# Some quadrant sums of a fast matrix product moved to adding DMAs, by other block signs, and kept in DRAM for reuse

## The edit

- The signs of the blocks are chosen so that more sums are sums and not differences, and an adding DMA of GpSimd can make them in place. S4 is made so in all 28 units, T1 and T4 in the eight F2 and the two UQ units. The products' signs are put right when they are evicted: VectorE adds or subtracts them, ScalarE gives them a scale of 1 or -1.
- In F2 and UQ, VectorE makes T3 in place from T2 and reads it from there; before, it wrote T3 to `pb_raw`.
- The T sums of F1 (T1 to T4 of fn, the same for the four F1 units of a batch) are made by the first F1 of a batch alone. ScalarE's queue stores each to DRAM (eight stores of 512 KB), and VectorE waits for a store to land ahead of the low part of the same slot, which there comes after the A sums of its step. The three later F1 units load them into `pb_raw` (eight loads each, on the queue of SyncE).
- In F2, the load of Q0 of the next weights is issued two steps earlier and that of Q1 two steps later. In F1, US and UD the loads for the next unit wait for the adding DMA of S4.
- The group norm's steps are spread over steps 6, 8, 10, 12 of a unit (6, 7, 8 before), and the second norm of batch 1 over three steps (one before).

```diff
-B_AT = {P2: B21, P1: B11, P4: B21, P5: B11, P3: B22}
+B_AT = [{P2: B21, P1: B11, P4: B21, P5: B11, P3: B22}, {P2: B21, P1: B11, P7: B11, P4: B21, P5: B12, P3: B22}]
...
+SIGN = [{P2: 1, P1: 1, P6: 1, P7: -1, P4: -1, P5: -1, P3: 1}, {P2: 1, P1: 1, P6: -1, P7: -1, P4: 1, P5: 1, P3: 1}]
...
+def plus_b(n):
+
+    return int(KINDS[n] in (F2, UQ))
+
+
+def in_place(n):
+
+    return KINDS[n] not in (F1, UK)
+
+
+def stores_t(n):
+
+    return KINDS[n] == F1 and n % UNITS_F == 0
+
+
+def loads_t(n):
+    return KINDS[n] == F1 and n % UNITS_F > 0
+
+
+def differences(n):
+
+    return (P6,) if plus_b(n) else (P6, P7) if in_place(n) else (P6, P7, P4, P5)
+
+
+
+def a_sums(n):
+
+    return ([] if weights(n) else ["S1_0", "S1_1"]) + ["S2_0", "S2_1", "S3_0", "S3_1"]
+
+
+def t_sums(n):
+
+    return ["T3_0", "T3_1"] if plus_b(n) else ["T1_0", "T1_1", "T4_0", "T4_1"] if in_place(n) else []
...
+            def load_t(gs):
+
+                n, s = divmod(gs, STEPS)
+                if not loads_t(n):
+                    return
+                for p in (P6, P7, P4, P5):
+                    for kh in range(2):
+                        if s == 2 * p - 3 + kh:
+                            if n % UNITS_F == 2 and p == P6 and kh == 0:
+                                sp.wait_ge(t_st, 16 * 8 * (batch(n) + 1))
+                            r = piece(n, p, kh)
+                            slot_free(sp, r)
+                            sp.dma_start(pb_raw[:, r % B_SLOTS], t_d[p - P6, kh]).then_inc(t_ld[r % B_SLOTS], 16)
...
+            def w_quad(n, q):
+
+                k = KINDS[n]
+                src = w1_d[n % UNITS_F // 2] if k == F1 else w2_d[n % UNITS_F // 2] if k == F2 else wt_d[
+                    {UK: "k", UQ: "q", UV: "v", UD: "d"}[k]]
+                return quad_in(src, q)
+
+            def add(dst, src, signal):
+                pool.dma_start(dst, src, accum_op=ALU.add).then_inc(signal, 16)
+
             for n in range(NU):
+                ar, br = A_AT[n][0], A_AT[n][1]
                 if weights(n):
-                    k = KINDS[n]
-                    src = w1_d[n % UNITS_F // 2] if k == F1 else wt_d[{UK: "k", UV: "v", UD: "d"}[k]]
                     ready_a(pool, n, A21)
-                    pool.dma_start(quad(RW, A21), quad_in(src, A22), accum_op=ALU.add).then_inc(s1_in, 16)
+                    add(quad(ar, A21), w_quad(n, A22), s1_in)
+                if plus_b(n):
+                    ready_b(pool, n, B12, 0)
+                    add(quad(br, B12), w_quad(n, B11), t1_in)
+                    pool.wait_ge(b_lo, piece(n, P2, 1) + 1)
+                    add(quad(br, B21), w_quad(n, B22), t4_in)
+                    pool.wait_ge(t1_in, 16 * plus_count(n))
+                    pool.wait_ge(t4_in, 16 * (2 * plus_count(n) - 1))
+                    add(quad(br, B21), quad(br, B12), t4_in)
+                pool.wait_ge(a_sum, sum_count(n, "S3_1"))
+                pool.wait_ge(a_lo, step(n, 2 * P6 + 1) + 1)
+                if not weights(n):
+                    ready_a(pool, n, A12)
+                add(quad(ar, A11), w_quad(n, A12) if weights(n) else quad(ar, A12), s4_in)
 
 
...
+                    if loads_t(n):
+                        act.wait_ge(t_ld[r % B_SLOTS], 16 * ld_slot_count(n, p, kh))
...
+                    if p == P7:
+                        act.wait_ge(t_sum, t_count(n, f"T3_{kh}"))
+                    elif p == P5 and plus_b(n):
+                        act.wait_ge(t1_in, 16 * plus_count(n))
+                    elif p == P5:
                         act.wait_ge(t_sum, t_count(n, f"T1_{kh}"))
+                    elif p == P4 and plus_b(n):
+                        act.wait_ge(t4_in, 16 * 2 * plus_count(n))
...
+                if stores_t(n) and p in differences(n):
+                    act.dma_start(t_d[p - P6, kh], pb_raw[:, r % B_SLOTS]).then_inc(t_st, 16)
...
             def s1(n, h):
                 if weights(n):
                     return
                 ready_a(dve, n, A21)
                 ready_a(dve, n, A22)
                 x = a_half(n, A21, h)
-                nc.vector.tensor_tensor(x, x, a_half(n, A22, h), ALU.add).then_inc(a_sum, 1)
+                tt(x, x, a_half(n, A22, h), ALU.subtract if plus_b(n) else ALU.add).then_inc(a_sum, 1)
 
             def s2(n, h):
 
                 ready_s1(dve, n, h)
                 dve.wait_ge(a_lo, step(n, 2 * P1 + h) + 1)
                 x = a_half(n, A11, h)
-                nc.vector.tensor_tensor(x, a_half(n, A21, h), x, ALU.subtract).then_inc(a_sum, 1)
+                tt(x, a_half(n, A21, h), x, ALU.subtract if plus_b(n) else ALU.add).then_inc(a_sum, 1)
 
             def s3(n, h):
                 ready_a(dve, n, A22)
@@ -1174,15 +1275,11 @@
                     dve.wait_ge(a_lo, step(n, 2 * P7) + 1)
                 elif n:
                     dve.wait_ge(a_lo, step(n - 1, 2 * P7 + 1) + 1)
-                nc.vector.tensor_tensor(vs[:], a_half(n, A22, h), a_half(n, A11, h), ALU.subtract).then_inc(a_sum, 1)
-
-            def s4(n, h):
-
-                dve.wait_ge(a_sum, sum_count(n, f"S3_{h}"))
-                dve.wait_ge(a_lo, step(n, 2 * P6 + h) + 1)
-                ready_a(dve, n, A12)
-                x = a_half(n, A11, h)
-                nc.vector.tensor_tensor(x, a_half(n, A12, h), x, ALU.subtract).then_inc(a_sum, 1)
+                s2, a22 = a_half(n, A11, h), a_half(n, A22, h)
+                if plus_b(n):
+                    stt(vs[:], s2, -1.0, a22, ALU.mult, ALU.subtract).then_inc(a_sum, 1)
+                else:
+                    tt(vs[:], s2, a22, ALU.subtract).then_inc(a_sum, 1)
 
             def sums(gs):
                 n, s = divmod(gs, STEPS)
@@ -1199,19 +1296,15 @@
                     s3(n, 0)
                 if s == 4:
                     s3(n, 1)
-                if s == 6:
-                    s4(n, 0)
-                if s == 7:
-                    s4(n, 1)
 
             def t1(n, kh):
 
-                if not in_place(n):
+                if not in_place(n) or plus_b(n):
                     return
                 ready_b(dve, n, B12, kh)
                 dve.wait_ge(b_lo, piece(n, P1, kh) + 1)
                 x = b_half(n, B11, kh)
-                nc.vector.tensor_tensor(x, b_half(n, B12, kh), x, ALU.subtract).then_inc(t_sum, 1)
+                tt(x, x, b_half(n, B12, kh), ALU.subtract).then_inc(t_sum, 1)
 
...
                 slot_free(dve, r)
                 if p == P7:
                     tt(x, b22, b12, ALU.subtract).then_inc(b_sum, 1)
+                elif p == P6 and plus_b(n):
+                    ready_b(dve, n, B22, kh)
+                    dve.wait_ge(t1_in, 16 * plus_count(n))
+                    tt(x, b22, b12, ALU.add).then_inc(b_sum, 1)
                 elif p == P6 and in_place(n):
                     ready_b(dve, n, B22, kh)
                     dve.wait_ge(t_sum, t_count(n, f"T1_{kh}"))
-                    tt(x, b22, b11, ALU.subtract).then_inc(b_sum, 1)
+                    stt(x, b11, -1.0, b22, ALU.mult, ALU.subtract).then_inc(b_sum, 1)
                 elif p == P6:
                     for q in (B11, B12, B22):
                         ready_b(dve, n, q, kh)
+                    part(tt(x, b12, b22, ALU.subtract))
+                    tt(x, x, b11, ALU.subtract).then_inc(b_sum, 1)
+                elif p == P5:
+                    tt(x, b11, b12, ALU.subtract).then_inc(b_sum, 1)
+                else:
                     part(tt(x, b22, b12, ALU.subtract))
-                    tt(x, x, b11, ALU.add).then_inc(b_sum, 1)
-                elif p == P5:
-                    tt(x, b12, b11, ALU.subtract).then_inc(b_sum, 1)
+                    part(tt(x, x, b11, ALU.add))
+                    tt(x, x, b21, ALU.subtract).then_inc(b_sum, 1)
+
+            def from_t2(n, kh):
+
+                t2 = pb_raw[:, piece(n, P6, kh) % B_SLOTS]
+                dve.wait_ge(b_sum, b_count(n, P6, kh))
+                if plus_b(n):
+                    dve.wait_ge(b_lo, piece(n, P1, kh) + 1)
+                    x = b_half(n, B11, kh)
+                    tt(x, t2, x, ALU.subtract).then_inc(t_sum, 1)
                 else:
-                    part(tt(x, b21, b22, ALU.subtract))
-                    part(tt(x, x, b12, ALU.add))
-                    tt(x, x, b11, ALU.subtract).then_inc(b_sum, 1)
-
-            def t4(n, kh):
-
-                dve.wait_ge(b_sum, b_count(n, P6, kh))
-                dve.wait_ge(b_lo, piece(n, P2, kh) + 1)
-                x = b_half(n, B21, kh)
-                nc.vector.tensor_tensor(x, x, pb_raw[:, piece(n, P6, kh) % B_SLOTS], ALU.subtract).then_inc(t_sum, 1)
+                    dve.wait_ge(b_lo, piece(n, P2, kh) + 1)
+                    x = b_half(n, B21, kh)
+                    stt(x, t2, -1.0, x, ALU.mult, ALU.subtract).then_inc(t_sum, 1)
 
             def b_low(n, p, kh):
                 r = piece(n, p, kh)
                 if p in differences(n):
                     src = pb_raw[:, r % B_SLOTS]
                 else:
```

(100 more changed lines are left out.)

27 lines of the change are left out of this document (13 added, 14 removed).

## The program it belongs to

```python
fn = _ln(ssm_out, g_ffn, b_ffn).reshape(b, s, d * d)
h = jax.nn.gelu(fn @ W1 + bb1, approximate=False)      # W1: 1024 x 4096
y = (h @ W2 + bb2).reshape(b, s, d, d)                 # W2: 4096 x 1024
x = ssm_out + y
...
std = group_norm(x, gamma, beta)
values, keys, queries = (conv1x1(std, W, b) for each of Wv, Wk, Wq)
weight = jnp.matmul(queries, keys) * float(c) ** (-0.5)
attention = jnp.transpose(jax.nn.softmax(weight, axis=2), (0, 2, 1))
out = jnp.matmul(attention, values)
return x + conv1x1(out, Wd, bd)
```

## Baseline

| | |
|---|---|
| time, median of 3 (lowest to highest) | 2430.52 us (2429.54 to 2430.67) |
| the profiled execution: its time, its span | 2428.14 us, 2426.4 us |
| PE busy | 2283.6 us, 94% |
| DVE busy | 1979.9 us, 82%, 1920 instructions |
| ACT busy | 1171.8 us, 48% |
| POOL busy | 24.6 us, 1% |
| DMA | 202.26 MB, mean 83 GB/s |
| the chain that ended last | PE 58%, DVE 30%, issue 9%, ACT 4% |

### One profiled run, no edit

One profiled execution on the slowest core, in us unless ns is written; L12 is line 12 of the kernel. 1 busy time (PEld: TensorE's weight loads), 2 busy tenths in 40 slices (PEclk: granted clock), 3 DMA queues, 4 the chain that ended last, 5 costly groups with the idle time before them and its releaser, 6 DMA issues.

```text
span 2426.4 us, 25765 instructions
## 1 busy us (share of the span) xinstructions
PE 2283.6 (94%) x10120; PEld 1861.2 (77%) x10120; DVE 1979.9 (82%) x1920; ACT 1171.8 (48%) x1250; POOL 24.6 (1%) x34
## 2 busy tenths in 40 slices
PE   4979998999999989999999999999999999999999
PEld 3767777777887877877778777778888887888887
DVE  6588988988788899778877888887887988779877
ACT  3464344345465453443544554435564544367542
POOL 1000000000000000000000000000000000000000
PEclk8699999999999999999999999999999999999999
DMA  3402313402532431223013313102223240130321
GB/s 148 157 5 96 106 51 104 131 26 99 150 108 87 156 139 44 52 70 87 34 37 87 114 60 122 70 26 78 54 87 122 93 150 1 70 87 1 87 73 67
DMA packets 104518, 202.26 MB, mean 83 GB/s; under 512 B 4688, under 2 KB 29264, under 8 KB 104400
## 3 DMA queue, kind: packets, MB, share of 16 engines
q1 hardware_dynamic: 96864, 185.88, 21.6%
q0 software_dynamic: 7392, 14.68, 3.6%
q10 hardware_dynamic: 144, 0.06, 0.0%
HBM read 170.98 MB, written 29.36 MB: 83 GB/s over the span
## 4 chain that ended last, share of the span: by engine, by line
PE 58%; DVE 30%; issue 9%; ACT 4%; DVEq 0%; DMA 0%; ACTq 0%
PE ps L715 54%; DVE ring_lo L1143 6%; DVE pb_lo L1143 3%; DVE vs L1177 2%; PE tp L589 2%; DVE reg_c L1292 2%; DVE pb_raw L1232 1%; DVE reg_w L1168 1%; PE ps L607 1%; DVE pb_raw L1241 1%; DVE reg_h L1292 1%; ACT pb_hi L850 1%; DVE pb_raw L1246 1%; DVE pb_raw L1247 1%; DVE pb_raw L1240 1%
## 5 line engine op out<-in xcount | busy, mean ns | idle before, releaser
L715 PE MATMUL ps<-pb_hi,ring_hi 128*128 128x512 f32 x3136 | 982.1, 394 | 91.2 <-DVE pb_lo L1143 52.9
L715 PE MATMUL ps<-pb_lo,ring_hi 128*128 128x512 f32 x3136 | 971.9, 391 | 0.0
L715 PE MATMUL ps<-pb_hi,ring_lo 128*128 128x512 f32 x3136 | 971.3, 391 | 0.0
L715 PEld LDWEIGHTS ps<-pb_hi,ring_hi 128*128 128x128 f32 x3136 | 584.7, 189 | 240.9 <-issue 114.4
L715 PEld LDWEIGHTS ps<-pb_lo,ring_hi 128*128 128x128 f32 x3136 | 592.0, 189 | 125.2
L715 PEld LDWEIGHTS ps<-pb_hi,ring_lo 128*128 128x128 f32 x3136 | 592.0, 189 | 125.1
L833 ACT ACTIVATE ring_hi<-reg_w 128x1024 fp32r<-128x1024 f32 x192 | 203.6, 1061 | 357.7 <-PE ps L715 301.0
L1143 DVE TENSOR_TENSOR ring_lo<-reg_w,ring_hi 128x1024 fp32r<-128x1024 f32 x192 | 233.8, 1218 | 67.1 <-ACT ring_hi L833 66.8
L850 ACT ACTIVATE pb_hi<-pb_raw 128x1024 fp32r<-128x1024 f32 x152 | 161.3, 1061 | 236.7 <-DVE pb_raw L1247 81.3
L833 ACT ACTIVATE ring_hi<-reg_h 128x1024 fp32r<-128x1024 f32 x108 | 114.9, 1064 | 310.9 <-PE ps L715 224.9
L1292 DVE TENSOR_TENSOR reg_c<-ps,reg_c 128x1024 f32<-128x1024 f32 x124 | 151.2, 1219 | 89.6 <-PE ps L715 89.6
(11 more groups left out here) (191 smaller groups left out, 1667.4 us busy)
## 6 DMA issues: line engine op xcount, KB each, us to landing
reg_w<-in_L_conv_W SPq DMA_DIRECT2D x64, 1024.0 KB, 5.6
reg_f<-x_scratch SPq DMA_DIRECT2D x24, 512.0 KB, 7.4
reg_w<-in_L_conv_W POOLq DMA_DIRECT2D x8, 1024.0 KB, 9.9
x_scratch<-reg_c SPq DMA_DIRECT2D x16, 512.0 KB, 6.2
reg_w<-in_L_conv_Wk_T SPq DMA_DIRECT2D x8, 1024.0 KB, 6.7
reg_w<-in_L_conv_Wv_T SPq DMA_DIRECT2D x8, 1024.0 KB, 6.1
reg_w<-in_L_conv_Wd_T SPq DMA_DIRECT2D x8, 1024.0 KB, 9.0
reg_c<-x_scratch SPq DMA_DIRECT2D x16, 512.0 KB, 9.3
```

The costliest lines, as they stand in the source:

```text
L715: last = nc.tensor.matmul(ps[h][:, e * HALF:(e + 1) * HALF], w[:, e * P:(e + 1) * P], m, start=p in (P1, P5, P2) and k == 0 and i == 0, st ...
```

## Forecast, written ahead of the run

The prediction took TensorE to bound the kernel, with 106 us without work as all that could be won. It summed 2430.5 - 62 (less VectorE work) + 38 (stores) = 2406 us, range 2384 to 2430.

## Timing with the edit

Run time went down by 1.4%.

| | before | after |
|---|---|---|
| time, median of 4 (lowest to highest) | 2430.03 us (2428.11 to 2430.67) | 2396.1 us (2395.07 to 2398.86) |
| span of the profiled execution | 2426.4 us | 2393.8 us |
| PE busy | 2283.6 us | 2271.0 us |
| DVE busy, instructions | 1979.9 us, 1920 | 1777.6 us, 1740 |
| POOL busy | 24.6 us | 99.3 us |

The ratio after to before is 0.9863, 95% interval 0.9846 to 0.9881: the change is faster by 34 us.

What follows compares the result with a forecast made beforehand.

Steps and rivals of the forecast that it cites:

- What bounds the kernel, and the most that less VectorE work can win: From 80 us on: TensorE bounds; its 106 us without work are all that less VectorE work can win.
- The gain, 62 us expected in three parts: About 24 us back in batch 1 (four pairs at up to 7), 30 in batch 0, 8 in the attention units.
- Most of the VectorE work removed was hidden: All units: 180 operations leave VectorE, most of that time hidden behind TensorE.
- The 220 us expected: VectorE work removed in S4, F2, Q and six F1 units: 180 x 1.22 = 220 us.
- Nothing put on the adding DMAs: S4, T1, T4: adding DMAs land in about 9.9 us, under two steps, with room before use; no cost put on them.
- The cost of the stores, 38 us expected: First F1 of each batch: VectorE waits for stores; about 17 us in either, 4 more in batch 1's; 38 us.
- the eight steps that make T: First F1 of each batch: a step becomes 7.2 to 9.6 us; eight take 67 us instead of 43.5.
- the four terms that it names: Step of the first F1: sum, ScalarE copy (1.1 us), store (3.2 alone, 6.2 among others), low part; 7.2 to 9.6 us.
- Its fear on the other side: Sixteen stores each hold VectorE 3 us longer and batch 0 gives back half: 2469 us at worst, some 2440 if half comes.
- Keeping T: Six F1 units: 14 operations each come off VectorE, counted within the 180 operations removed.

## Looking back

### Why the prediction was right in direction and range, and 10 us too high

The prediction said 2406 us, 24 us faster; the kernel took 2396.1 us, 34 us faster.

**The main cause.** The kernel became faster because VectorE, which in some steps of the feed-forward products F1 and F2 and of the attention products UK and UQ had more work than the 5.4 us that TensorE needs for a step of 24 matmuls, lost 180 operations, while most of the DMAs that took them over landed in time. The larger part is T1 and T4 (sums of quadrants of the B side) made by adding DMAs in the eight F2 and two UQ products: with these two, and the separate T3, back on VectorE the kernel took 2424.9 us and not 2396.1, and the F2 and UQ products rose by 28 us, to what they had taken before the change. The rest is in F1 and UK, mostly from S4 (a sum of the A side) by DMA and from keeping the T sums of F1 in DRAM. Against it stands the wait of VectorE for its own stores of these T sums in the first F1 of each batch: without that wait, with stores of other data of the same size at the same place, the kernel took 2368.7 us.

**What bounds the kernel, and the most that less VectorE work can win.** Said: TensorE, with 106 us without work from 80 us on. This held: 85 us are left.

**The gain, 62 us expected in three parts.** Outside the first F1 of each batch, batch 1 was expected to win 24 us and won 21.9, batch 0 30 and won 25.5, the attention products 8 and won 7.4 (3.5 in UK and 4.0 in UQ). US, UV, UO and UD won nothing (620.4 and 620.5 us), though S4 left VectorE there too: they already took 77.2 to 77.8 us each against a full rate of 76.2. In all 55 us for 62. The first F1 of the two batches won too, under their loss: with S4 by DMA and no T kept they took 83.5 and 85.1 us, and 86.6 and 87.1 before the change. These 5 us belong to what less VectorE work gives, and the prediction summed over all four pairs of a batch. With them 60 us of the 62 came.

**Most of the VectorE work removed was hidden.** Said, and it held: 180 operations went, VectorE's busy time fell by 202 us, and the kernel won 55 us of it ahead of the losses. The 220 us expected came from 1.22 us an operation. Where nothing holds them, VectorE's operations start 1.13 to 1.14 us apart though each lasts 1.22 (1072.78, 1073.90, 1075.04, 1076.17 us in the trace of the kernel after), and 180 x 1.13 = 203 us. The Trainium skill, "VectorE: DVE Perf Modes", in its section "The DRAIN you can't avoid", says that an operation waits until the pipe of the one before is empty and that one which is not held starts earlier; the starts in these traces agree with the second.

**Nothing put on the adding DMAs.** The time allowed for them was right: they landed in 8.0 to 9.1 us at the median (the slowest in 17), and in the list of waits neither ScalarE nor VectorE waits for one. But nothing was too little, for they delay other transfers. In the first F1 of batch 0 the store of a T sum issued 2.9 us behind the adding DMA of S4 landed in 7.2 us and held VectorE for 6.2; with S4 on VectorE and no such DMA it landed in 2.6. What this costs in time was not measured by itself. The Trainium skill, "DMA: Bandwidth & Descriptors", section "SWDGE vs HWDGE vs iDMA", says that a DMA which accumulates has to be issued by GpSimd; so it is here, and GpSimd's busy time rose from 24.6 to 99.3 us for 58 more of them, on an engine that nothing waits for.

**The cost of the stores, 38 us expected.** This is the step that missed. With T made anew in every F1 and all else kept, the two first F1 took 83.5 and 85.1 us, and as built 95.1 and 100.1: the stores cost 11.7 and 15.0 us, 26.6 in all, against 17 and 21. The mechanism was right: with the wait alone taken away the two fell by 11.2 and 14.4 us. The term was mis-sized at both ends of its sum. It let the eight steps that make T take 67 us in place of 43.5, the full rate of TensorE. In the traces VectorE needed, from the start of the first of these T sums to the end of the last low part (the second half of a split operand, which VectorE writes over the T sum once its store has landed), 50.3 and 55.3 us before the change, and 61.4 and 68.2 after: 11.1 and 12.9 us more, and not 23.5 less some lead. These units were far from full rate before; the prediction allowed for such a loss in batch 1 only. And the four terms that it names (1.22 us a sum operation, 1.1 for ScalarE's copy, 3.2 for the store, 1.22 for the low part) add up to 6.7 to 9.2 us a step and 61 for the eight, not to 7.2 to 9.6 and 67. A store landed in 2.8 us at the median, near the 3.2 put in.

Its fear on the other side, that every store lands late among other transfers, came true in part: four of the sixteen took more than 4 us, up to 8.0. The slowest was issued behind 4 MB of loads, held VectorE for 6.95 us and TensorE for 8.4.

So the sum, 62 won and 38 lost, came out as 60 won and 27 lost. That the time lies 10 us under the forecast comes from the cost of the stores, 11 us less than said; the gain was right to 2 us.

**What the prediction did not ask: whether each part pays.** Keeping T was booked as 14 operations less in each of six F1 products. With T made anew in every F1 and all else kept, the kernel took 2383.2 us, 13 us less than with it: the later F1 lose 14.4 us by that, the two first ones win 26.6. Part of the gain was there without it: with T kept, VectorE has room for S4 in F1, and with S4 gone it has nearly room for T. S4 by DMA is worth 18 us without keeping T (2400.9 to 2383.2 us), under 10 with it.

**One size expected ahead of the runs was wrong too:** with S4 back on VectorE, F2 was expected to lose 0.7 us each. It lost nothing (651.6 and 651.9 us). The 0.6 us that an F2 product lost in its step 6 before the change are thus not owed to S4, which VectorE makes there. They came back with T1, T4 and the separate T3 on VectorE. Before the change T3 was made in steps 4 and 5, just ahead of the low parts that step 6 uses, and is not made there any more; that this is the cause was not tried alone.

Not tried: a store of T from another buffer than the one whose place the low part takes (`pb_raw` and `pb_lo` share memory, hence the wait). The 2368.7 us were measured with stores of other data and stand for that wait alone.

### What to carry to other kernels

Price work taken off a busy engine by the step in which it is made: here 40 operations in F2 and UQ were worth 28 us, and 56 others 18 us or under 10 by what else had been moved. Before a result is kept in DRAM to be used again, look at what the making unit does while the store is under way. Here the wait for the stores stood in the fixed order of an engine that had no time left, and it cost 26.6 us, where the six units that no longer made the sums won 14.4. The longest waits came where other transfers, loads or an adding DMA, were issued just ahead. Count the cost of a wait from what the steps take now, and not from the full rate. Measure the parts of such a change one by one, as two that free the same steps do not add up.

### What the runs showed of the hardware

In the kernel after, a store of 512 KB landed in 2.8 us at the median of sixteen and in 8.0 us at worst. In the stretch of the slow one, 856.9 to 864.8 us, the DMA engines' share was up to 1.01 (windows: us, busy PE, PEclk, DMA share, GB/s):

```profile
850.00:860.00 10.00, 7.10 (x24) 0.83 0.57 183
860.00:868.00 8.00, 0.37 (x2) 0.62 1.01 391
868.00:872.00 4.00, 4.00 (x11) 0.50 0.54 204
```

The Trainium skill, "DMA: Bandwidth & Descriptors", section "Latency and other measured facts", gives an access to HBM 0.2 us on average and 2 us at high load, as the main part of a DMA's fixed cost. The trace agrees in direction; here the store took 5 us longer than the median, more than those 2 us, most of it in the stretch in which 391 GB/s were moved. The loads ahead of it may be in it besides the latency; no run here takes the two apart.

An adding DMA just ahead did the like: the fourth store of the first F1 of each batch landed in 7.2 and 4.6 us behind the adding DMA of S4 (1 MB, 10.3 and 8.5 us to landing), and in 2.6 us in both when VectorE made S4 and that DMA was not issued. A DMA that adds 1 MB to SBUF landed in 8.0 us at the median from SBUF and 9.1 from DRAM, and took GpSimd 1.29 us.

The last of the three windows shows a second price of such a stall. TensorE did almost nothing from 860 to 868 us, and in the next 4 us its granted clock was 0.50, the 1.2 GHz level, with 11 matmuls where 4 us at full rate hold 18.
